# The third weight sum of each gate/up quad formed by POOL instead of VectorE

**Profiler page.** One profiled execution on the slowest core, in us unless ns is written; L12 is line 12 of the kernel. 1 busy time (PEld: TensorE's weight loads), 2 busy tenths in 40 slices (PEclk: granted clock), 3 DMA queues, 4 the chain that ended last, 5 costly groups with the idle time before them and its releaser, 6 DMA issues.

```text
span 640.3 us, 10139 instructions; the slowest of 8 cores (637.1 to 640.3 us)
## 1 busy us (share of the span) xinstructions
PE 615.2 (96%) x2924; PEld 281.6 (44%) x2924; DVE 485.1 (76%) x769; ACT 250.1 (39%) x543; POOL 90.7 (14%) x147
## 2 busy tenths in 40 slices
PE   1799999999999999999999999999999999999996
PEld 1345444444444444444444444444444444444443
DVE  1355455768797888998899997879788788799954
ACT  2535423131214555555544121245545545521112
POOL 6910000300001211110100111221000000010101
PEclk9999999999999999999999999999999999999999
DMA  8999996399200962311305221322231131000211
GB/s 198 217 243 219 155 158 80 86 169 158 34 1 18 335 240 67 132 67 67 114 18 93 40 99 55 145 99 100 98 132 67 67 132 67 2 0 33 101 66 67
DMA packets 35238, 67.80 MB, mean 106 GB/s; under 512 B 19184, under 2 KB 19184, under 8 KB 34672
## 3 DMA queue, kind: packets, MB, share of 16 engines
q0 software_dynamic: 13248, 46.14, 28.4%
q1 hardware_dynamic: 21936, 21.01, 12.5%
HBM read 45.12 MB, written 8.39 MB: 84 GB/s over the span
## 4 chain that ended last, share of the span: by engine, by line
PE 92%; issue 2%; DMA 1%; DVE 1%; ACT 1%; POOL 1%; POOLq 0%; DVEq 0%; ACTq 0%
PE pb L483 44%; PE pb L490 21%; PE pb L408 18%; PE pb L415 9%; DMA t_w<-wgu 1%; PE pb L393 1%; POOL t_haar L292 1%; ACT t_xh L601 1%; DVE t_w L866 0%; DVE t_bst L833 0%; DVE t_w L870 0%; ACT t_yb L724 0%; DVE pb L998 0%; POOL t_slab L287 0%; DVE t_yb L943 0%
## 5 line engine op out<-in xcount | busy, mean ns | idle before, releaser
L483 PE MATMUL pb<-t_x1T,t_w 128*128 128x512 bf16 x768 | 174.5, 379 | 1.2 <-ACT t_sg L691 0.7
L408 PE MATMUL pb<-t_xh,t_slab 128*128 128x512 bf16 x512 | 115.6, 385 | 2.9 <-ACT t_xh L601 2.9
L483 PEld LDWEIGHTS pb<-t_x1T,t_w 128*128 128x128 bf16 x768 | 74.7, 98 | 93.0 <-issue 3.7
L490 PE MATMUL pb<-t_wd,t_h 128*128 128x512 bf16 x384 | 85.5, 379 | 0.0
L408 PEld LDWEIGHTS pb<-t_xh,t_slab 128*128 128x128 bf16 x512 | 50.4, 99 | 64.1 <-issue 7.0
L691 ACT ACTIVATE t_sg<-pb 128x512 f32<-128x512 f32 x96 | 57.1, 595 | 31.5 <-DVE pb L998 31.5
L483 PE MATMUL pb<-t_tx,t_w 128*128 128x512 bf16 x288 | 66.0, 379 | 0.5 <-issue 0.2
L483 PE MATMUL pb<-t_x1n,t_w 128*128 128x512 bf16 x288 | 66.1, 379 | 0.0
L490 PE MATMUL pb<-t_tf,t_hs 128*128 128x512 bf16 (+1 forms) x300 | 65.1, 370 | 0.1
L490 PEld LDWEIGHTS pb<-t_wd,t_h 128*128 128x128 bf16 x384 | 37.6, 98 | 45.3
L415 PE MATMUL pb<-t_wo,t_mix 128*128 128x512 bf16 x256 | 56.6, 379 | 0.0
(11 more groups left out here) (80 smaller groups left out, 701.0 us busy)
## 6 DMA issues: line engine op xcount, KB each, us to landing
t_w<-wgu POOLq DMA_DIRECT2D x24, 768.0 KB, 4.1
t_xr<-xn SPq DMA_DIRECT2D x16, 512.0 KB, 13.7
t_xr<-bout POOLq DMA_DIRECT2D x16, 512.0 KB, 55.0
y<-t_yb SPq DMA_DIRECT2D x15, 512.0 KB, 2.7
t_w<-wgu POOLq DMA_DIRECT2D x24, 256.0 KB, 3.0
t_wd<-wd POOLq DMA_DIRECT2D x4, 1536.0 KB, 9.5
t_slab<-wq POOLq DMA_DIRECT2D x8, 256.0 KB, 17.7
t_slab<-wv POOLq DMA_DIRECT2D x8, 256.0 KB, 19.5
```

What stands on the lines that cost most here:

```text
L408: mm = e.matmul(pb[2 * (b % 2) + si], slabt(c, si)[:, 128 * kk:128 * (kk + 1)], xh[:, u // 2, kk, TG * (u % 2):TG * (u % 2 + 1)], start=(k ...
L483: mm = e.matmul(pb[bank], w[:, 128 * kk:128 * (kk + 1)], x[:, kk, :], start=(opens and kk == 0), stop=(kk == 3), skip_group_check=True)
L490: mm = e.matmul(out, left[:, c], right[:, c], start=(opens and c == 0), stop=(c == NK - 1), skip_group_check=True)
```

**Starting point.**

| what | value |
|---|---|
| time, median of 3 runs | 642.04 us (641.16 to 642.35) |
| the profiled execution's own time | 641.93 us |
| its span, slowest core (of 637.1 to 640.3) | 640.3 us |
| TensorE busy / VectorE / ScalarE / POOL | 96% / 76% / 39% / 14% |
| granted TensorE clock, that core | 0.999 |
| quads of the first half, 195 to 343 us: TensorE, VectorE, POOL busy | 146.71, 127.24, 17.46 us |
| quads of the second half, 416 to 561 us | 145.00, 116.72, 14.64 us |
| third weight sum on VectorE (L875), 128x1024 bf16, x24 | 684 ns median |
| first and second weight sums (L866, L870), 128x2048 bf16, x24 each | 1215 and 1225 ns median |
| POOL rstd steps at 257.7 us (L319, then L322) | 0.24 and 0.57 us |
| x1_norm in quad 3 (L849), starting at 239.60 us | 0.81 us |

**Computes.**

```python
x = _layernorm(x + _L0_attn_ref(x, W_qkv, b_qkv, W_out, b_out, weight_q, weight_v))
# _L0_ffn_ref: DIM = 1024, HIDDEN = 3072, integer weights times SCALE
gate = jnp.einsum('bsd,hd->bsh', x, wg)
up = jnp.einsum('bsd,hd->bsh', x, wu)
h = jax.nn.silu(gate) * up
ffn = jnp.einsum('bsh,dh->bsd', h, wd)
x = _layernorm(x + ffn)
```

**Change tried.** A new POOL function `w_difference(j)` forms slot 6, with a semaphore `s_wm` of its own, after POOL has issued the loads of quad j and ahead of its rstd steps; `w_sum` on VectorE keeps the first two sums, and M1 waits for `s_wm`.

```diff
@@ -200,6 +200,7 @@
     s_xt = S("x_sum")
     s_wgu = [S(f"wgu{i}") for i in range(2)]
     s_wf = S("w_sum")
+    s_wm = S("w_difference")
     s_gu = S("gate_up")
     s_p5 = S("m5_copy")
     s_cp = S("corner_copy")
@@ -314,6 +315,17 @@
                 e.wait_ge(s_gu, _gu_done(j - 2, "N6u"))
             e.dma_start(out=w[:, 3072:4096], in_=wgu_d[j % NQ][:, 3072:4096]).then_inc(s_wgu[j % 2], 16)
 
+        def w_difference(j):
+            w = wslot[j % 2].rearrange("p (s f) -> p s f", f=1024)
+            e.wait_ge(s_wgu[j % 2], 32 * (j // 2 + 1))
+            if j == NQ:
+                e.wait_ge(s_dn, 7 * 3 + 6)
+            elif j == NQ + 1:
+                e.wait_ge(s_dn, 7 * 3 + 7)
+            if j >= 2:
+                e.wait_ge(s_gu, _gu_done(j - 2, "N6u"))
+            e.tensor_tensor(out=w[:, 6], in0=w[:, 1], in1=w[:, 2], op=ALU.subtract).then_inc(s_wm, 1)
+
         def rstd_pool(L):
             e.wait_ge(s_ag, L + 1)
             e.tensor_scalar(out=rs[:, L % 2:L % 2 + 1], in0=mv[:, 2 * (L % 2) + 1:2 * (L % 2) + 2], scalar1=EPS,
@@ -350,6 +362,8 @@
         for t in range(10, NT):
             bias_add(t)
         wgu_load(1)
+        w_difference(0)
+        w_difference(1)
         e.wait_ge(s_half, 1)
         rstd_pool(11)
 
@@ -371,7 +385,8 @@
             if j in (2, 3):
                 wd_load(2 * (j - 2))
                 wd_load(2 * (j - 2) + 1)
-            elif j in (4, 6, 8, 10):
+            w_difference(j)
+            if j in (4, 6, 8, 10):
                 rstd_pool(10 + j // 2)
             elif j == NQ + 1:
                 rstd_pool(NT + 6)
@@ -547,7 +562,7 @@
                     e.wait_ge(s_pc, 6)
             else:
                 e.wait_ge(s_silu, 4 * j)
-            e.wait_ge(s_wf, 3 * j + 2)
+            e.wait_ge(s_wf, 2 * j + 2)
             product(j, "M5g")
             product(j, "N2g")
             if q == 0:
@@ -564,7 +579,7 @@
                 e.wait_ge(s_pc, 8)
             product(j, "N2u")
             e.wait_ge(s_w, 2 * j + 1)
-            e.wait_ge(s_wf, 3 * j + 3)
+            e.wait_ge(s_wm, j + 1)
             if q == 0:
                 e.wait_ge(s_xt, 5 * hh + 2)
             product(j, "M1g")
@@ -866,13 +881,9 @@
                 e.tensor_tensor(out=w[:, 4:6], in0=w[:, 0:4:3], in1=w[:, 2:3].to_broadcast([128, 2, 1024]),
                                 op=ALU.add).then_inc(s_wf, 1)
             elif i == 1:
-                e.wait_ge(s_wf, 3 * j + 1)
+                e.wait_ge(s_wf, 2 * j + 1)
                 e.tensor_tensor(out=w[:, 0:4:3], in0=w[:, 0:4:3], in1=w[:, 1:2].to_broadcast([128, 2, 1024]),
                                 op=ALU.add).then_inc(s_wf, 1)
-            else:
-                if j == NQ:
-                    e.wait_ge(s_dn, 7 * 3 + 6)
-                e.tensor_tensor(out=w[:, 6], in0=w[:, 1], in1=w[:, 2], op=ALU.subtract).then_inc(s_wf, 1)
 
         def wd_in_place(i):
             c = slice(4 * (i % 3), 4 * (i % 3) + 4)
@@ -1045,7 +1056,7 @@
             inverse(c, 1)
             y1_add(c)
             stats(c, s_y1)
-            if 4 <= c < 7:
+            if 4 <= c < 6:
                 w_sum(0, c - 4)
         for t in range(8, NT):
             y1_add(t)
@@ -1076,7 +1087,7 @@
                         h_mult(j - 1, 3)
                     w_pre(j, 1)
                 if q < NQ - 1:
-                    for i in range(3):
+                    for i in range(2):
                         w_sum(j + 1, i)
                 else:
                     for i in range(3):
```

**Predicted.** TensorE was taken to bound the kernel in the gate/up quads; -0.5 us (part of the 0.67) + 1.6 + 0.4 made +1.5 us, so 643.5 us, range 641.2 to 646.5.

**Effect.** New time over old: 1.0201, so slower.

The changed kernel took 654.99 us (median of 6 executions, 651.56 to 657.09) against 641.37 us for the kernel before (also 6 executions; the 642.04 us of the table above is the median of three): 1.0201 times as long, 95% interval 1.0172 to 1.0231. That is 13.6 us more, where 1.5 us more was forecast, and outside the range of 641.2 to 646.5 us. Executions in which the four cores of a die ran at a lower granted clock and took longer are in no time and no ratio here: two of the four with one difference put off, and three of the 13 of the kernel before that stand beside the last run.

What follows compares the result with a forecast made beforehand.

Steps and rivals of the forecast that it cites:

- TensorE bounds the quads: Gate/up quads: TensorE is busy 96% of the span, so work off VectorE pays only where TensorE waits for it.
- the wait after quad 2: Quad 2: TensorE idles 0.67 us behind the SiLU; at most 0.67 us comes back, entered as -0.5 us.
- a difference takes 2.6 us on POOL: POOL's 128x1024 difference: estimated by elements at 2.6 us, from 128x512 adds of 1.28 us.
- the way upwards: A longer POOL operation would add about 1 us in each of four quads, giving 647 us.
- the route by which quads 3, 5, 7 and 9 lose 0.4 us each: Rstd behind POOL's difference delays VectorE's normalisation and L998 by some 0.7 us: about 0.4 us stall per quad, 1.6 us.
- how the overlap was priced: Where weights land: POOL stretched beside VectorE's two large sums, its rstd taking 1.17 us there against 0.24 us elsewhere.
- that term: Second half's start: TensorE's 0.38 us wait for VectorE's second sum grows by about 0.4 us if overlap stretches VectorE.

Runs made afterwards that it cites:

- the last run: All 24 differences on POOL as in the changed kernel, each moved to where VectorE reads PSUM, rstd and next loads ahead: 642.52 us, ratio 1.0013 to the kernel before.

**Why the prediction was wrong.**

The main cause of the 13.6 us: POOL's difference, 2.12 us long and reading SBUF, runs while VectorE wants to do its two 128x2048 weight sums, and a VectorE operation whose two inputs are both in SBUF all but stands still until POOL's has ended. The first sum took 2.48 us by its median and up to 3.16 us, in place of 1.22 us. In a quad that is up to 1.9 us more for VectorE where 0.68 us had been taken away, the final subtractions and the SiLU behind them came late, and TensorE waited. With the same 24 differences on POOL, moved to a place where VectorE reads PSUM, the kernel took 642.52 us against 641.64 us of before (ratio 0.9995 to 1.003), and the sums took 1.22 us again.

- That TensorE bounds the quads, so that what is taken off VectorE pays only where TensorE waits for it: right. With the differences out of the way, 24 times 0.68 us less on VectorE gained nothing that can be measured.
- That up to 0.67 us, the wait after quad 2, would come back: it stood on one core; on the others TensorE waited 0 to 0.5 us in all for the SiLU, so little of it could come back in the time of the slowest core, whichever that is. In the changed kernel TensorE waits 0.43 us after quad 2 on the slowest core, and six more times for the SiLU elsewhere. With the differences where VectorE reads PSUM, no such wait is over 0.3 us on any core, and the time is not shorter.
- That a difference takes 2.6 us on POOL, by an estimate from its f32 additions: near enough, 2.12 us, and 2.25 us on the mean in the changed kernel, where VectorE held three of them. A longer difference was named as the way upwards, and it was not that.
- That the normalisation, behind POOL's rstd, is the route by which quads 3, 5, 7 and 9 lose 0.4 us each, 1.6 us in all: the route exists and was too small. With rstd put ahead of the difference 3 us came back (651.95 us), and 10.6 us of loss stayed.
- The step that failed is how the overlap was priced: POOL was taken to be stretched beside VectorE's sums, and VectorE's side was put at 0.4 us in one place and at nothing in the quads. Measured, the first sum grew by 0.93 us on the mean in 24 quads, and TensorE's waits for the SiLU came to 5.3 to 8.7 us over the cores. The row it rested on was a POOL step of 128x1, one element a partition, at 421.70 us, that took 1.17 us in place of 0.24 us. It ended at 422.87 us, 0.08 us after the VectorE sum that had begun ahead of it in the kernel before:

```profile
421.56 1.23 DVE L866 TENSOR_TENSOR t_w<-t_w 128x2048 bf16<-128x2048 bf16 x1
```

So it had waited for the sum to end. Taken the other way round, which that row alone does not show and the runs do, VectorE waits out POOL's 2.12 us.

- At the second half's start that term was 0.4 us, and the wait grew from 0.38 us to 2.0 to 2.3 us over the cores. On some cores the granted clock fell behind such a wait: over 5 us it was 0.66, that is a part of the stretch at 1.2 GHz, and 16 matmuls took 5.30 us in place of 3.61 us. The prediction had no term for it.

The loss is not the same on all cores, and the time is that of the slowest. In the profiled execution, the longest of the six, core 1, whose clock stayed at 0.999, is 8.7 us longer than before, and TensorE's waits there for the SiLU, for the second weight sum at the second half's start and once in the out-projection are 8.4 us more. Core 0, the slowest, is 18.2 us longer (637.3 to 655.5 us). Waits like core 1's, three stretches at the lower clock (TensorE is busy 620.5 us in place of 615.7 us on core 1), and 2 us more of waiting for its first inputs make about 16 us of that; the rest, and why its inputs came later, was not looked into.

The Trainium skill states the mechanism, page "SBUF — State Buffer", section "Who interferes with whom": a VectorE instruction with two SBUF inputs contends with a GpSimd (POOL) instruction that reads SBUF, because its second input comes through a read interface that the two share. By the same section the shared pair of ports is an exclusive lock, and whoever issues first has it for the whole instruction. The runs agree: a multiplication with both inputs in SBUF went from 0.69 to 2.08 us beside a difference; one with an input in PSUM took 0.68 us beside it, and VectorE's statistics, with one input, in SBUF, 0.68 us; and POOL's difference took 3.17 us where a sum of VectorE had begun ahead of it.

Four steps of the argument are shown by runs: the overlap and not the handing over (an unused copy of the difference, beside the unchanged kernel, took 657.65 us), the queue's order as a side cost (3 us), both operands in SBUF and not bf16 as what is held (with the differences beside the f32 multiplications 653.62 us, the sums at 1.22 us), and no loss left that can be told from none with the overlap gone (at most 0.3%, about 2 us, by the interval). The last of these also changed the order of POOL's queue, which is worth 3 us by the run that changed it alone. How much of the 13.6 us is the lower clock, and why it fell on some cores and not on others with the same wait, stays open.

**What to carry to other kernels.**

Before an elementwise operation goes from VectorE to POOL, look at what VectorE does in the 2 us in which POOL will run: here two-input operations wholly in SBUF stood still, and the move cost more than it relieved, while those with an operand in PSUM, or with one input only, went on. If the move is wanted, put POOL's operation by a semaphore behind a known VectorE instruction and not behind a DMA's landing, where it starts together with the very work that waits for the same data. And ask of a tiny operation that a trace shows several times as long as elsewhere whether it ends with an operation of the other engine: then it was held, as here, and not slowed; price the reverse case by the full length of the holder.

**What the runs showed of the hardware.**

- The holding goes both ways, and lasts until the other's instruction ends. POOL's 128x1 rstd steps took 1.18 and 1.53 us beside VectorE's sums and 0.24 and 0.57 us elsewhere; POOL's 128x1024 difference took 2.12 us, and 3.17 us where it began just behind a sum; one of VectorE's 128x128 subtractions of the inverse transform, 0.22 us elsewhere, took 2.67 us, beside the first difference.
- The same bf16 difference costs 0.68 us on VectorE and 2.12 us on POOL, 3.1 times as much.
- The granted clock fell to 0.66 over 5 us behind a wait of TensorE of 2.0 us on one core and stayed at its upper level behind one of 2.2 us on another.
- Taking one overlap away moved it: with only the second half's first difference put off, the wait of 2.1 us became one of 0.5 us and one of 2.8 us in the next quad.
